# A recurrence in one pass over all images instead of four groups, stored block by block, and a statistics join at another tick

### What does this kernel compute?

```python
x = x + conv(_ln_c(x), W)              # norm over channels, banded convolution along a row
t = tokens(x)                          # (128 images, 3136 tokens, 128 channels), rows of 56 in order
# ffn(_ln_t(t)):
Wx = einsum('bti,hi->bth', ln_t, W)
Wx = (Wx - mean) * rsqrt(var + eps) * gamma + beta   # mean, var over all images and tokens
def step(yt, wx_t):                    # 3136 steps in order, y0 = 0
    yt = sigmoid(wx_t + yt @ V.T)
    return yt, yt
t = t + ys
```

### What was edited?

All 16 images run at once. The rows are dealt out by the host so that unit u (of 4) holds rows u, u+4, u+8, ...; a segment is now four rows, 14 segments per image, and 8 images by 14 segments are again 112 columns in each of two chains. There is one warm-up (on the last unit, which holds the row before each segment) and 4 x 14 live blocks. x1 is loaded by units in two halves: units 3 and 0 at the end of the first pass, unit 1 behind it, unit 2 by ScalarE's queue when unit 0 is used up. The roots of all units are loaded once and spread with pick_one, which selects a row. GpSimd writes the sum to a double-buffered block, which SyncE stores at once, 448 KB a block. The join of a turn's statistics is issued four ticks later, with its input double-buffered, and the sum of a turn's parts five ticks after the turn's end (before: two).

```diff
-GROUP = 4
-GROUPS = OWN // GROUP
 CHAINS = 2
-IPC = GROUP // CHAINS
-SEG = 56
-SEGS = TOK // SEG
+IPC = OWN // CHAINS
+UNITS = 4
+UTOK = TOK // UNITS
+SEGS = UTOK // W
 COLS = IPC * SEGS
 BT = 4
 WARM = 24
 WB = WARM // BT
-BPG = WB + SEG // BT
-BLOCKS = GROUPS * BPG
-LIVE = SEG // BT
+LIVE = W // BT
+BLOCKS = WB + UNITS * LIVE
...
+def unit_of(n):
+
+    b = n - WB
+    return UNITS - 1 if b < 0 else b // LIVE, BT * (b % LIVE)
...
+        last_unit = [half_unit(0), half_unit(IMAGES)]
+        even_unit = [half_unit(XS0 + 2 * TOK), half_unit(XS0 + 4 * TOK)]
+        odd_unit = [half_unit(XS0), half_unit(XS3)]
+        unit = [even_unit, odd_unit, even_unit, last_unit]
...
             sp.wait_ge(s_passa, 1)
-            load_group_rstd(1)
-            pad_group_rstd(1)
-            load_group_tokens(1)
-            for q in range(GROUPS):
-
-                sp.wait_ge(s_out, (q + 1) * LIVE * CHAINS)
-                sp.dma_start(out_tok[:, q * GROUP:(q + 1) * GROUP],
-                             chunk[q % 2].rearrange("p b s t -> p b (s t)")).then_inc(s_st, 16)
-                if q + 2 < GROUPS:
-                    sp.wait_ge(s_st, 16 * (q + 1))
-                    load_group_rstd(q + 2)
-                    load_group_tokens(q + 2)
-            sp.wait_ge(s_st, 16 * GROUPS)
+            for h in range(CHAINS):
+                load_half_unit(1, h)
+            for b in range(UNITS * LIVE):
+                u, t0 = unit_of(WB + b)
+                sp.wait_ge(s_out, CHAINS * (b + 1))
+                sp.dma_start(out[u, :, t0:t0 + BT, :].rearrange("c t n -> c (t n)"),
+                             ob[:, b % 2].rearrange("p t h c -> p (t h c)")).then_inc(s_st[b % 2], 16)
+            for i in range(2):
+                sp.wait_ge(s_st[i], 16 * UNITS * LIVE // 2)
...
+            for n in range(WB, BLOCKS):
+                b = n - WB
+                u, t0 = unit_of(n)
+                at_least(pool, s_st[b % 2], 16 * (b // 2))
                 for h in range(CHAINS):
                     pool.wait_ge(s_y[h], (n + 1) * BT)
-                    v = chunk[q % 2][:, IPC * h:IPC * (h + 1), :, BT * b:BT * (b + 1)].rearrange("p b s t -> p (b s) t")
-                    pool.tensor_tensor(v, v, ys[:, n % 2, :, h, :].rearrange("p t c -> p c t"), ALU.add).then_inc(s_out, 1)
+                    x1 = unit[u][h][:, :, :, t0:t0 + BT].rearrange("p i s t -> p (i s) t")
+                    pool.tensor_tensor(ob[:, b % 2, :, h, :].rearrange("p t c -> p c t"), x1,
+                                       ys[:, n % 2, :, h, :].rearrange("p t c -> p c t"), ALU.add).then_inc(s_out, 1)
...
             for n in range(BLOCKS):
-                k, b = n % 2, n % BPG - WB
-
-                at_least(act, s_out, sum(CHAINS for m in range(n - 1) if m % BPG >= WB))
...
+                k, b = n % 2, n - WB
+
+                at_least(act, s_out, CHAINS * (b - 1))
+                if b == LIVE + 1:
+
+                    for h in range(CHAINS):
+                        act.dma_start(unit[2][h].rearrange("p i s t -> p i (s t)"),
+                                      x1_dram[IPC * h:IPC * (h + 1), :, 2 * UTOK:3 * UTOK].rearrange("b c t -> c b t")
+                                      ).then_inc(s_ch[2], 16)
...
                 if at == 0:
-                    at_least(dve, s_agg, t.n // (AGG * TPI))
+                    at_least(dve, s_agg, turn - 1)
                 dve.wait_ge(s_z, 2 * t.n + 1)
-                dve.bn_stats(zstat[:, at, :], zbank[0][:, 0:TN]).then_inc(s_bn, 1)
...
+                dve.bn_stats(zstat[:, turn % 2, at, :], zbank[0][:, 0:TN]).then_inc(s_bn, 1)
...
                     batch_stats(tz)
-                    join_first(tz)
-                    if tz.n % (AGG * TPI) == 1 and tz.n > 1:
+                    if tz.n % (AGG * TPI) == JOIN_AT and tz.n > JOIN_AT:
+                        join_first(tz.n // (AGG * TPI) - 1)
+                    if tz.n % (AGG * TPI) == JOIN_AT + 1 and tz.n > JOIN_AT + 1:
                         join_sums(tz.n // (AGG * TPI) - 1)
...
-                pe.matmul(rcbank[h][:, 0:BT * COLS], ones2[:, :],
-                          rg[q % 2][:, IPC * h:IPC * (h + 1), :, t0:t0 + BT].rearrange("p b s t -> p (b s) t"),
+                roots = rg.rearrange("p (i s t) -> p i s t", i=IPC, t=W)
+                pe.matmul(rcbank[h][:, 0:BT * COLS], pick_one[:, UNITS * h + u, :],
+                          roots[:, :, :, t0:t0 + BT].rearrange("p i s t -> p (i s) t"),
                           start=True, stop=True).then_inc(s_rc, 1)
...
+    order = np.arange(H).reshape(SEGS, UNITS).T.reshape(H)
+    blocks = [np.ascontiguousarray(b[:, :, order]) for b in blocks]
+    rolled = [np.ascontiguousarray(b[:, :, order]) for b in rolled]
```

More of the change, by code:

```diff
@@ L61 @@
 TURNS = PAIRS // AGG
+JOIN_AT = 3
 FILL = 8
@@ L85 @@
 WB = WARM // BT
-BPG = WB + SEG // BT
-BLOCKS = GROUPS * BPG
-LIVE = SEG // BT
+LIVE = W // BT
+BLOCKS = WB + UNITS * LIVE
 TOLERANCE = 2.0 ** -20
 AGREED = float(C * OWN * (SEGS - 1))
-FCH = 112
+FCH = W
 FCHUNKS = TOK // FCH
@@ L157, in metaformer_layer @@
     band_weights = bass.AP(band_dram.tensor, 0, [[2 * row + 4, HALF // 2], [row, 2 * TAPS], [128, TAPS], [1, 4]])
-    out_tok = out.rearrange("b c h w -> c b (h w)")
     def pair_tokens(blocks, pair):
@@ L192, in metaformer_layer @@
         ul = carve(USLOTS * 2 * TN // 2).bitcast(F16).rearrange("p (k i t) -> p k i t", k=USLOTS, i=2)
-        zstat = carve(AGG * TPI * 6).rearrange("p (n k) -> p n k", k=6)
+        zstat = carve(2 * AGG * TPI * 6).rearrange("p (b n k) -> p b n k", b=2, k=6)
         zpart = carve(2 * 2 * AGG * TPI).rearrange("p (b k n) -> p b k n", b=2, k=2)
@@ L205, in metaformer_layer, with half_unit @@
         xhl = carve(XHSLOTS * 2 * XHW // 2).bitcast(F16).rearrange("p (k a n) -> p k a n", k=XHSLOTS, a=2)
[L210 to L220, removed]
-        ys = carve(2 * BT * CHAINS * COLS).rearrange("p (k t h c) -> p k t h c", k=2, t=BT, h=CHAINS)
[L222 to L226, removed]
+        IMAGES = IPC * UTOK
+        XS0 = 4 * TN + (PLSLOTS + PUSLOTS) * TOK
+        XS3 = XS0 + 3 * 2 * TOK
+        assert IMAGES == 2 * TOK
+        def half_unit(first):
+            return arena[:, first:first + IMAGES].rearrange("p (i s t) -> p i s t", i=IPC, t=W)
+        last_unit = [half_unit(0), half_unit(IMAGES)]
+        even_unit = [half_unit(XS0 + 2 * TOK), half_unit(XS0 + 4 * TOK)]
+        odd_unit = [half_unit(XS0), half_unit(XS3)]
+        unit = [even_unit, odd_unit, even_unit, last_unit]
+        taken[0] = 2 * IMAGES
+        rg = carve(IMAGES // 2).bitcast(F16)
+        ys = carve(2 * BT * CHAINS * COLS).rearrange("p (k t h c) -> p k t h c", k=2, t=BT, h=CHAINS)
+        assert taken[0] <= XS0
+        taken[0] = XS3 + IMAGES
         xr_h = carve(CHAINS * BT * COLS).bitcast(F16).rearrange("p (k h n) -> p k h n", k=2, h=CHAINS)
         xr_l = carve(CHAINS * BT * COLS).bitcast(F16).rearrange("p (k h n) -> p k h n", k=2, h=CHAINS)
+        ob = carve(2 * BT * CHAINS * COLS).rearrange("p (k t h c) -> p k t h c", k=2, t=BT, h=CHAINS)
         yw = carve(CHAINS * IPC * (SEGS + 1)).rearrange("p (h i s) -> p h i s", h=CHAINS, i=IPC)
-        y0 = carve(COLS)
         apart = carve(IPC * SEGS).rearrange("p (i s) -> p i s", i=IPC)
-        agree = carve(GROUPS * CHAINS)
+        agree = carve(CHAINS)
         agree_sum = carve(1)
@@ L270, in metaformer_layer @@
         blank = sb("blank", [128, TN], F16)
+        y0 = blank[:, 0:2 * COLS].bitcast(F32)
         gam = sb("gam", [128, 1])
@@ L332, in metaformer_layer @@
         s_passa = sem("pass_a_over")
-        s_ch = [sem(f"group_loaded{i}") for i in range(2)]
-        s_rg = [sem(f"group_rstd_loaded{i}") for i in range(2)]
+        s_ch = [sem(f"unit{i}_loaded") for i in range(UNITS)]
+        s_rg = sem("unit_rstd_loaded")
         s_pad = sem("rstd_rows_padded")
@@ L345, in metaformer_layer @@
         s_apart = sem("compare_step")
-        s_cmp = sem("group_compared")
-        s_st = sem("group_stored")
+        s_st = [sem(f"block_stored{i}") for i in range(2)]
         s_agreed = sem("agreement_summed")
@@ L468, in _, with load_half_unit, load_rstd, pad_rstd @@
                 do(*args)
[L471 to L482, removed]
+            def load_half_unit(u, h):
+                sp.dma_start(unit[u][h].rearrange("p i s t -> p i (s t)"),
+                             x1_dram[IPC * h:IPC * (h + 1), :, UTOK * u:UTOK * (u + 1)].rearrange("b c t -> c b t")
+                             ).then_inc(s_ch[u], 16)
+            def load_rstd():
+                for q in range(2):
+                    for h in range(CHAINS):
+                        first = 64 * q + 32 + UNITS * h
+                        sp.dma_start(rg[first:first + UNITS, :].rearrange("u (i t) -> u i t", t=UTOK),
+                                     rstd_dram[q, IPC * h:IPC * (h + 1)].rearrange("b (u t) -> u b t", u=UNITS)
+                                     ).then_inc(s_rg, 16)
+            def pad_rstd(first, last):
```

(110 more changed lines are left out.)

### Where does the old version spend its time?

How to read it: one execution, slowest core, us unless ns; L and a number is a source line. 1 busy time by engine, 2 the same in 40 slices (tenths; PEclk the granted TensorE clock), 3 DMA queues, 4 the chain that set the end, 5 groups by cost and what they waited for, 6 DMA issues and landing times. The chain is left out here.

```text
span 2555.3 us, 50148 instructions; the slowest of 8 cores (2547.8 to 2555.3 us)
## 1 busy us (share of the span) xinstructions
PE 2438.2 (95%) x17838; PEld 1001.9 (39%) x17838; DVE 2175.9 (85%) x3535; ACT 2079.8 (81%) x3800; POOL 2128.4 (83%) x1217
## 2 busy tenths in 40 slices
PE   4899999999999999999999999999999999799996
PEld 1333333333333333333333333333333333366664
DVE  4788888888888888898888888888888888789995
ACT  3788888888888888888888888888888887577774
POOL 5798999899989998999989998999899986454444
PEclk8999999999999999999999999999999999899998
DMA  8978778887878877878897788777888872635522
GB/s 204 244 179 228 197 200 197 227 210 201 200 204 210 199 197 194 224 192 202 202 248 196 194 197 230 194 198 199 219 201 202 202 217 81 199 104 203 203 102 102
DMA packets 82093, 498.57 MB, mean 195 GB/s; under 512 B 9848, under 2 KB 18092, under 8 KB 67756
## 3 DMA queue, kind: packets, MB, share of 16 engines
q1 hardware_dynamic: 81844, 495.31, 74.0%
HBM read 437.27 MB, written 51.69 MB: 191 GB/s over the span
## 5 line engine op out<-in xcount | busy, mean ns | idle before, releaser
L389 POOL TENSOR_TENSOR arena<-arena 128x896 f32<-128x896 f32 x440 | 920.3, 2091 | 165.5 <-ACT arena L642 165.1
L572 POOL TENSOR_TENSOR arena<-arena 128x896 f16<-128x896 f32 x448 | 854.6, 1908 | 23.1 <-ACT arena L654 18.2
L1006 PE MATMUL banks<-arena,cw_all 64*128 64x448 f16 x7056 | 750.2, 354 | 1.0 <-DVE arena L802 0.7
L802 DVE TENSOR_TENSOR arena<-arena,banks 128x896 f32<-128x896 f32 x448 | 482.5, 1077 | 177.5 <-PE banks L1006 176.1
L1021 PE MATMUL banks<-arena,wc_h 128*128 128x448 f16 x1792 | 486.3, 353 | 10.7 <-ACT banks L662 5.8
L813 DVE SCALAR_TENSOR_TENSOR arena<-arena,banks 128x896 f32<-128x896 f32 x448 | 482.9, 1078 | 8.7 <-PE banks L994 8.3
L1006 PEld LDWEIGHTS banks<-arena,cw_all 64*128 64x128 f16 x7056 | 312.3, 94 | 408.0 <-issue 145.8
L1038 PE MATMUL banks<-arena,sel_pair 128*32 128x448 f32 x896 | 425.6, 557 | 36.2 <-DVE arena L389 18.5
L618 ACT CAST arena<-banks 128x448 f16<-128x448 f32 x448 | 235.0, 525 | 266.2 <-DVE banks L789 264.8
L642 ACT ACTIVATE arena<-arena 128x896 f32<-128x896 f32 x448 | 420.7, 940 | 25.7 <-DMA arena<-r 22.0
L624 ACT ACTIVATE arena<-arena 128x896 f32<-128x896 f32 x448 | 427.2, 953 | 2.5 <-DVE arena L802 2.5
(11 more groups left out here) (140 smaller groups left out, 2916.9 us busy)
## 6 DMA issues: line engine op xcount, KB each, us to landing
arena<-x SPq DMA_DIRECT2D x64, 1792.0 KB, 10.9
arena<-r SPq DMA_DIRECT2D x124, 784.0 KB, 18.6
arena<-x SPq DMA_DIRECT2D x64, 1344.0 KB, 16.3
arena<-r SPq DMA_DIRECT2D x132, 448.0 KB, 13.0
arena<-r SPq DMA_DIRECT2D x124, 336.0 KB, 16.3
x_dram<-arena SPq DMA_DIRECT2D x8, 3136.0 KB, 22.2
arena<-x_dram SPq DMA_DIRECT2D x4, 6272.0 KB, 23.8
out_x<-arena SPq DMA_DIRECT2D x4, 6272.0 KB, 19.9
```

The lines of the kernel that those rows point to most:

```text
L389: eng.tensor_tensor(low, low, two_steps(k + TN, up_at(t)), ALU.add).then_inc(s_fold, 1)
L572: pool.tensor_tensor(ul[:, t.n % USLOTS], xs[:, t.pair % XSLOTS, :, TN * t.g:TN * (t.g + 1)], uh[:, t.n % USLOTS], ALU.subtract).then_inc( ...
L802: dve.tensor_tensor(v, v, cbank[:, :, 0:TN], ALU.add).then_inc(s_x1, 1)
L1006: return pe.matmul(cbank[:, i, 0:TN], w[half, tap, :], rows, start=first, stop=last)
```

### What were the times without the change?

| | |
|---|---|
| time, median of 3 runs (lowest to highest) | 2555.72 us (2555.32 to 2594.39) |
| profiled execution: its own time, and its span | 2557.1 us, 2555.3 us |
| spans of the eight cores | 2547.8 to 2555.3 us |
| busy: TensorE, VectorE, ScalarE, GpSimd | 95%, 85%, 81%, 83% |
| 1100 to 2090 us (first pass), of 990 us: TensorE, VectorE, GpSimd | 976.25, 865.71, 914.64 us |
| 2306 to 2381 us (recurrence), of 75 us: TensorE, VectorE, ScalarE, GpSimd | 74.15, 68.02, 55.90, 36.89 us |
| the same stretch: share of the DMA engines, granted clock | 0.49, 1.00 |
| 2531 to 2556 us, of 25 us: TensorE, VectorE, ScalarE, GpSimd | 0.19, 3.54, 0.14, 2.66 us |
| last comparison work on VectorE ends | 2535.1 us |
| load of a group's x1; store of a group's output | 6272 KB each, 23.8 and 19.9 us to landing |

### What was predicted before the run?

The prediction took TensorE to limit the recurrence, busy for 74.15 of 75 us. It summed 2555.7 - 67 (blocks) - 17 (end) - 20 (join) = 2452 us, plus 4 us for load and stores: 2456 us, range 2436 to 2484.

### Did it help?

Run time went down by 3.7%.

| | before | after |
|---|---|---|
| time, median | 2555.52 us | 2460.8 us (2459.74 to 2465.54) |
| ratio | | 0.963, 95% interval 0.9595 to 0.9664 |
| spans of the cores | 2547.8 to 2555.3 us | 2448.0 to 2458.6 us |
| start to the recurrence's weights ready | 2220.5 us | 2200.4 us |
| from there to GpSimd's last two adds | 306.2 us | 243.7 us |

The last three lines are read from the timelines, as means of the eight cores: the marks are the copy of the weights to a_h on VectorE and the start of the last adds on GpSimd. The three stages gave 20.1, 62.5 and 15.1 us, 97.7 us together (the table is rounded).

What follows compares the result with a forecast made beforehand.

Steps and rivals of the forecast that it cites:

- Blocks: In the recurrence, limited by TensorE: 18 blocks of 3.74 us go, all on the path, 67 us less.
- Allowance for the load and the stores: In the recurrence: 4 us added for the third unit's load, issued from ScalarE, and for stores running beside it.
- likeliest miss: In the recurrence: a small loss from block stores returning the double-buffered output late; stores up to about 4.7 us are free.
- the feared case of 2680 us: In the recurrence: if stores took 13.0 us, two blocks would cost 15.8 us, 56 blocks 442 us, ending near 2680 us.
- The end: After the last store's issue: 448 KB in place of 6272 KB, about 4 to 5 us instead of 21.6, about 17 less.
- The join: In the first pass: one 0.8 us TensorE wait per turn goes; 31 turns give at most 25 us, counted as 20.
- the freed tick: In the first pass: the 0.53 us join moves to a tick without normalization work, saving 0.8 us per turn.

### Why was the prediction right, and which terms were mis-sized?

The prediction was 2456 us (2436 to 2484), faster by over 2%; the time is 2460.8 us against 2555.5, ratio 0.963. The main cause is that the recurrence is limited by TensorE and paid by the block, and one pass over all images needs one warm-up instead of four: 62 blocks in place of 80. This stage fell from 306.2 to 243.7 us (mean of the eight cores). Two smaller causes stand beside it: the join of the statistics gave 20 us in the first pass, and the small last store 15 us at the end.

**Blocks: forecast 67 us, 18 blocks at 3.74.** Right in kind. Matmuls, sigmoids and adds kept their durations, and live blocks still take 3.74 us. The removed blocks were warm-up blocks, which by themselves take 3.68 us: 66 us. With 18 warm-up blocks added to the changed kernel it took 2524.9 us, 64 more. Not seen in the forecast: at each of the three changes of group of the kernel before, comparisons held VectorE. There one block took 7.35 us, and the next ones were quicker (3.19) until the time was in part made up: 23.5 us for six blocks, where six of 3.68 are 22.1, so 1.4 us net each time. So 66 + 4 = 70 us went.

**Allowance for the load and the stores: forecast 4 us, measured about 8.** This is the term that was sized worst; the forecast named a small loss of this kind as its likeliest miss, but worked its 4 us out from no row. A store of one block (448 KB) lands in 2.5 us, well under the 4.7 us that two output buffers leave free, so the feared case of 2680 us never came near. But the third unit's 6272 KB were issued at once from ScalarE's queue, and beside them stores took up to 9.7 us (8.7 to 10.6 at most on the eight cores). GpSimd waited for its buffers (13.1 us in 4 waits on core 1), ScalarE for GpSimd, TensorE for ScalarE. About 1 us of the loss (an estimate from the durations of a few products) is the clock: behind TensorE's longest pause, 4.4 us, the granted clock was 0.68 over 4 us, and two products took 0.61 to 0.77 us instead of 0.37 to 0.47. With the same bytes issued in 11 parts between the stores, on the stores' own queue, TensorE was busy for 35.00 us of the 35 us of the load instead of 28.12, at the same DMA share of 0.83, and the recurrence fell by 8 us; the kernel took 2448 to 2451 us. Whether the parts or the queue did it was not tried apart. The Trainium skill, page DMA: Bandwidth & Descriptors, section Queues, rings and completion order, has each DMA engine take turns between the queues, a packet at a time. With packets of one size in both queues that would about double a store's time (an estimate); the trace shows nearly four times at worst, so it bears out the direction and not that size.

70 less 8 is the 62 us that were measured for the stage.

**The end: forecast 17 us, measured 15.** The old last store moved 6272 KB and took 19.9 us to land; the new one moves 448 KB. With the last unit stored at once the changed kernel took 2477.1 us, 16 more. From the issue of the last store the new end takes about 6.9 us (9.6 less 2.7 for the adds), where 4 to 5 were forecast, of which no row gave the start and completion. The landing takes 2.5 us; behind it some 4 us pass, where about 2 passed before. What they are was not tried; most of them, 3.6 us, pass with the one large store at the end too (26.1 us, less 2.8 for the adds and 19.7 to land).

**The join: forecast 20 us, measured 20.** The main point held: the join moved alone in the kernel before made the recurrence start 20 us earlier, all of the first pass's gain, and the kernel took 2538.5 us against 2555.0. But that the number came out to the microsecond is luck. The forecast took TensorE's 15 waits for VectorE in 990 us, 11.9 us, as one wait of 0.8 us per turn of 14 ticks, each behind a join. The waits are of two kinds: on core 7, 11 stand behind a join and last 0.67 to 0.69 us, one more is as long without a join, and three last 1.27 us without one. Of the last kind the changed kernel has four in the same stretch. So 7.5 of the 11.9 us were the join's, by which 31 turns give about 15 us (an estimate); 20 went, and where the other 5 come from these waits do not show.

The forecast named the freed tick as the reason; the traces show what made a join of 0.53 us cost more than it lasts. It pushed the norm step's tensor_scalar in the next tick behind the start of a GpSimd instruction. There that operation takes 1.74 us instead of 0.43, and VectorE hands over too late. With the join moved, its median is 0.44 us. With the join three ticks later still, again one tick ahead of such a tensor_scalar, the median went back to 1.42 us and the kernel to 2482 us: the delay itself gives nothing, the place everything. And where the two instructions fell together by themselves in the changed kernel, with no join near, TensorE waited 0.68 us just the same.

The Trainium skill, page SBUF — State Buffer, section Who interferes with whom, says that a tensor_scalar can run in a mode that contends with GpSimd, and that the later of the two is blocked for the whole instruction of the other. The trace agrees in the main: the tensor_scalar that started 0.40 us into a 1.90 us GpSimd instruction ended 0.24 us after it. In some cases, though, the tensor_scalar was the one held up when it started some 0.1 us ahead of GpSimd's instruction by the profile (2.26 us at 1439.08 us on core 0 of the changed kernel), so a start as near as that does not tell who waits.

Against the forecast the blocks and group changes gave 3 us more, the load took 4 us more, and the end gave 2 us less; these nearly cancel, and that the total came so close is owed to that. The forecast was a net gain of 100 us; the stages sum to 97.7 us on the mean core, and the median time fell by 94.7 us.

### What carries over to other kernels?

Cost a serial stage by its blocks, and look at which blocks go: warm-up blocks and live ones had different paces. When an output leaves through a small ring of buffers, try issuing a large load beside it in parts between the stores: here the average load on the DMA engines was the same and the loss of 8 us went. And ask of a small instruction on a nearly full VectorE not only how long it lasts but what it pushes against a running GpSimd instruction; moving a 0.53 us instruction by four ticks was worth 20 us. Before pricing a wait from a total and a count, list the single waits: two kinds can hide in one mean.

### What did the runs show of the hardware?

- A tensor_scalar on 64x448 float32 takes 0.44 us free and 1.74 us when it starts 0.40 us into a GpSimd tensor_tensor of 1.90 us; up to 2.3 us was seen. Where it cost TensorE a wait, this was 0.54 to 0.69 us, with a join ahead or without.
- A store of 448 KB landed in 2.5 us in the recurrence, in 8.7 to 10.6 us at most (by core) beside a load of 6272 KB issued at once on another queue, and in 4.9 to 6.4 us at most beside the same load in parts of one or two images on its own queue.
- Behind a pause of 4.4 us of TensorE in the recurrence the granted clock was 0.68 over 4 us (core 1 of the changed kernel), after 1.00 up to the pause.
- GpSimd's add of 128x448 took 1.37 us both with 4 contiguous outputs in a row in place and with outputs 896 bytes apart.
